# Selective-scan block: 12 of 32 states turned through ScalarE and TensorE, 13 products with C on GpSimd

## The chip, the cores and the metric

One core of one Trainium2 chip runs the kernel. The metric is device time in microseconds for one launch, the median of three runs.

## The reference

For each of 32 rows (512 tokens, 256 channels): layernorm, a selective scan with 16 states forwards and one with 16 states backwards, an expert FFN that gates the sum, and a residual.

```python
def _selective_scan(x, x_proj_w, dt_proj_w, dt_proj_b, A_log, Dp):
    A = -jnp.exp(A_log)
    dbc = jnp.einsum('bld,nd->bln', x, x_proj_w)
    delta, Bm, Cm = jnp.split(dbc, [DT_RANK, DT_RANK + D_STATE], axis=-1)
    delta = jax.nn.softplus(jnp.einsum('blr,dr->bld', delta, dt_proj_w) + dt_proj_b)
    deltaA = jnp.exp(delta[..., None] * A)
    BX = delta[..., None] * Bm[:, :, None, :] * x[..., None]
...
    _, hs = jax.lax.associative_scan(comb, (deltaA, BX), axis=1)
    y = jnp.einsum('blds,bls->bld', hs, Cm)
    return y + Dp * x
...
x = L0_attn_x                      # (32, 512, 256)
xn = _layernorm(x, axis=-1)
s = scan(xn) + reversed scan(reversed xn)
g = _silu(xn + 0.3 * (FFN of the row's expert, 256 -> 512 -> 256, then Wo))
x = x + s * g
```

## The kernel before

A loop runs over the 32 rows, and each row takes 32 steps, one for each state of the forward and then of the backward direction; a tile of a step is 128 partitions x 1024 elements (two halves of the channels x 512 tokens). In every step ScalarE computes the decay exp(delta*A), the product bx = dx*B is formed, VectorE scans (L788), the state is multiplied with C (hc), and TensorE adds hc to the sum in PSUM (L1022). In 24 steps GpSimd forms bx from a B broadcast by DMA (L446); in the other 8, the turned ones, ScalarE scales dx in token-major layout by a column of B (L555) and TensorE transposes the result into the PSUM slot of that step (L997). In 22 steps VectorE multiplies with C, after TensorE has broadcast it into one shared PSUM tile (L766, L1005); in 10 steps GpSimd does it, three steps late (L434). The projections, delta and the FFN of the next row are spread over the same steps and share one PSUM bank (fps) that ScalarE or VectorE empties. Each engine runs its own fixed order of instructions, tied to the others by semaphores; the scan of step s needs the state slot of step s-4 to be free, and a decay in PSUM needs the scan of two steps before to be over.

Of the kernel before, what the change touches and what calls it, by code (L numbers as in the profile page):

```python
# [5 lines left out]
def mamba_moe_block(nc, x, xw_f, dtw_f, dtb_f, alog_f, d_f, xw_b, dtw_b, dtb_b, alog_b, d_b,  # L6
# [15 lines left out]
    P = 128  # L22
# [10 lines left out]
    HSLOTS = 4  # L33
    BRING, CRING, C_AHEAD = 8, 5, 2
    TSLOTS = 2

    MEAN, SCALE, SHIFT, NORM = 0, 1, 4, 6
    TRANS, XNT, PROJECT, HIGH, LOW = (6, 7), (8, 9), (8, 9), 11, 12
    B_TURN, B_COPY = 11, 13
    EXPAND, ABS = (14, 15, 21, 22), (16, 17, 23, 24)  # L40
    EXP, LN, SQUARE, RATIO = (18, 25), (19, 26), (20, 27), (21, 28)
    LOG1P, STEPSIZE, DX = (25, 36), (27, 39), (28, 43)
    DX_TURN, DX_COPY = (28, 29, 44, 45), (30, 31, 46, 47)
    FFN_IN, HIDDEN, GELU = (16, 16, 17, 17, 18, 18, 19, 19), (18, 19, 20, 21), 31
    FFN_OUT, GATE = (31, 31, 32, 32, 34, 34, 35, 35), (35, 38)
    SILU, Y_OUT, Y_RESIDUAL = 10, 1, 5

    TURNED, SCALED_AT, TURN_LEAD = (6, 9, 12, 15, 22, 25, 28, 31), (2, 5, 8, 12, 18, 22, 25, 28), 3
    POOL_B = [s for s in range(STEPS) if s not in TURNED]
    POOL_C, C_LAG, ADD_LAG = (3, 6, 9, 12, 14, 17, 19, 22, 25, 28), 3, 2  # L50
    ON_DVE = [s for s in range(STEPS) if s not in POOL_C]
    NT, NBX, ND, NPC = len(TURNED), len(POOL_B), len(ON_DVE), len(POOL_C)
    ADDED = [s for i in range(STEPS + ADD_LAG) for s in ((i - ADD_LAG,) if i - ADD_LAG in POOL_C else ()) + ((i,) if i in ON_DVE else ())]
    EDGED = [s for s in range(STEPS) if s in TURNED and TURNED.index(s) % (NT // 2) < TSLOTS
             or s in POOL_B and (s % N < DSLOTS or s - DSLOTS in TURNED)]
# [9 lines left out]
    with ctx:  # L65
# [73 lines left out]
        btok = sb("btok", [P, 2, C, 2, N])  # L139
        dxb = sb("dxb", [P, TSLOTS, C, D])  # L140
        decay_sb = sb("decay_sb", [P, TSLOTS, DT, T])
# [119 lines left out]
        def _(sp):  # L261
# [84 lines left out]
            def load_b(row, par, j):  # L346

                wait_alone(sp, s_bx, row * NBX + j - BRING + 1)
                if j == 0:
                    wait_alone(sp, s_bstored, row * 32 + 32)  # L350
                g, n = POOL_B[j] // N, POOL_B[j] % N
                sp.dma_start(b_sb[:, j % BRING, :], b_dram[par, g, n:n + 1, :].broadcast_to([P, T])).then_inc(s_bsb[j % BRING], 16)

            def load_c(row, par, i):

                wait_alone(sp, s_hcp, row * NPC + i - CRING + 1)
                g, n = POOL_C[i] // N, POOL_C[i] % N
                sp.dma_start(c_sb[:, i % CRING, :], b_dram[par, g, N + n:N + n + 1, :].broadcast_to([P, T])).then_inc(s_csb[i % CRING], 16)

# [8 lines left out]
            def body(row, par, last):  # L368
                first, second_last = isinstance(row, int) and row == 0, isinstance(row, int) and row == NB - 2
                for i in range(NBX):  # L370
                    j = i + BRING - 1
                    if j < NBX:
                        load_b(row, par, j)
                    elif not last:
                        load_b(row + 1, 1 - par, j - NBX)
                    for s in POOL_C:
                        ahead = POOL_C.index(s) + C_AHEAD
                        if on_bx(s) == i and ahead < NPC:
                            load_c(row, par, ahead)
                        elif on_bx(s) == i and not last:  # L380
                            load_c(row + 1, 1 - par, ahead - NPC)
                    if POOL_B[i] == 8:
                        if not first:
                            store(row - 1)
                        load_residual(row)
                        if not last:
                            load_expert(row + 1)
                    if POOL_B[i] == 11 and not last:
                        if not second_last:
                            load_x(row + 2)  # L390
                        move_bc(row + 1, 1 - par)
# [6 lines left out]
        def _(pool):  # L398
# [29 lines left out]
            def times_c(row, s):  # L428

                pool.wait_ge(s_scan, row * STEPS + s + 1)  # L430
                i = on_pool(s)
                pool.wait_ge(s_csb[i % CRING], (row * (NPC // CRING) + i // CRING) * 16 + 16)
                wait(pool, s_red, added_through(row, s - RING))
                nc.gpsimd.tensor_tensor(hc[:, s % RING, :, :], hs[:, s % HSLOTS, :, :],  # L434
                                        c_sb[:, i % CRING, :].unsqueeze(1).broadcast_to([P, DT, T]), ALU.mult).then_inc(s_hcp, 1)

            def times_b(row, s):
                g, i = s // N, on_bx(s)
                pool.wait_ge(s_bsb[i % BRING], (row * (NBX // BRING) + i // BRING) * 16 + 16)
                if s % N == 0:  # L440

                    pool.wait_ge(s_dx, row * 2 + g + 1)

                used = POOL_B[i - RING]
                wait(pool, s_scan, (row if i >= RING else row - 1) * STEPS + used + 1)
                nc.gpsimd.tensor_tensor(bx[:, i % RING, :, :], dx[:, g, :, :],  # L446
# [50 lines left out]
        def _(act):  # L497
# [22 lines left out]
            def copy_xnT(row, par, k):  # L520
                act.wait_ge(s_pf, row * UNITS + k + 1)
                if k == 0:

                    wait(act, s_red, (row - 2) * STEPS + 1)
                    wait(act, s_dx, (row - 1) * 2)
# [21 lines left out]
            def scale_dx(row, par, i):  # L547
                g, n = TURNED[i] // N, TURNED[i] % N
                if i == 0:
                    act.wait_ge(s_btok, row + 1)  # L550
                if i % (NT // 2) == 0:
                    act.wait_ge(s_dxT, row * 4 + g * 2 + 2)
                wait(act, s_bxT, row * NT + i - TSLOTS + 1)
                for c in range(C):
                    A(dxb[:, i % TSLOTS, c, :], dxT[:, g, c, :], ACT.Copy, scale=btok[:, par, c, g, n:n + 1]).then_inc(s_dxb, 1)  # L555

# [44 lines left out]

            def front(row, par, s):
                if s == SCALE:
                    normalise_scale(row)
                if s == NORM:
                    normalise(row)
                if s in XNT:
# [7 lines left out]
                if s in ABS:  # L615
                    absolute(row, par, ABS.index(s))
                if s in EXP:
                    exp_abs(row, EXP.index(s))
# [4 lines left out]
                if s in LN:  # L623
                    log_one_plus(row, LN.index(s))
                if s in HIDDEN:
                    hidden(row, HIDDEN.index(s))
                if s == GELU:
# [39 lines left out]
            A(lexp[:, :], router_ps[0:NB, 384:384 + NE], ACT.Exp, bias=lneg[:, :], accum_out=lsum[:, :]).then_inc(s_ra, 1)  # L667
            for s in range(NORM + 1, XNT[1] + 1):
                front(0, 0, s)

            for s in range(XNT[1] + 1, STEPS):
                front(0, 0, s)
            act.preload_act_table_set(exp_ln)
            def make_decay(row, par, s):
# [3 lines left out]
                if s in TURNED:  # L678
                    i = TURNED.index(s)
                    used = TURNED[i - TSLOTS]  # L680
                    wait(act, s_scan, (row if i >= TSLOTS else row - 1) * STEPS + used + 1)
                    to = decay_sb[:, i % TSLOTS, :, :]
# [15 lines left out]
            def body(row, par, last):  # L698
                for s in range(STEPS):
                    if s + DSLOTS < STEPS:  # L700
                        make_decay(row, par, s + DSLOTS)
# [16 lines left out]
        def _(dve):  # L718
# [50 lines left out]
            def scan(row, s):  # L769
                g, n = s // N, s % N  # L770
                u = slice(None) if g == 0 else slice(None, None, -1)
                if s in TURNED:
                    i = TURNED.index(s)
                    dve.wait_ge(s_bxT, row * NT + i + 1)
                    data, factor = dps[s % DSLOTS][:, :, :], decay_sb[:, i % TSLOTS, :, :]
                else:
                    i = on_bx(s)
                    dve.wait_ge(s_bx, row * NBX + i + 1)
                    data, factor = bx[:, i % RING, :, :], dps[s % DSLOTS][:, :, :]
# [104 lines left out]
        def _(pe):  # L884
# [105 lines left out]
            def turn_bx(row, i):  # L990
# [4 lines left out]
                for k in range(DT):  # L995
                    for c in range(C):
                        ins = nc.tensor.transpose(dps[s % DSLOTS][:, k, c * P:(c + 1) * P],  # L997
                                                  dxb[:, i % TSLOTS, c, k * P:(k + 1) * P], ident[:, :])
                ins.then_inc(s_bxT, 1)
# [6 lines left out]

            def skip_term(row, par):

                wait(pe, s_yg, row)
                for c in range(C):  # L1010
                    for k in range(DT):
                        M(yps[:, c, k * P:(k + 1) * P], xnT[:, par, k, c * P:(c + 1) * P], dskip_diag[:, k, :],
                          start=(c % 2 == 0 and k == 0), stop=False, skip_group_check=True)

# [83 lines left out]
            def body(row, par, last):  # L1098
                for s in range(STEPS):
# [4 lines left out]
                    if s + TURN_LEAD in TURNED:  # L1104
                        turn_bx(row, TURNED.index(s + TURN_LEAD))
                    if s == 0:
                        skip_term(row, par)
                    if s - ADD_LAG in POOL_C:
# [34 lines left out]
```

## Time and profile before

| | before |
|---|---|
| time, median of 3 runs | 3502.25 us (3498.01 to 3502.28) |
| profiled execution | 3496.35 us, span 3494.6 us |
| VectorE (DVE) busy | 3210.3 us, 92% |
| GpSimd (POOL) busy | 3084.2 us, 88% |
| ScalarE (ACT) busy | 2744.9 us, 79% |
| TensorE (PE) busy | 2468.6 us, 71% |
| DVE scan, L788 | 768 x 2275 ns and 256 x 2280 ns |
| DVE product with C, L766 | 704 x 1201 ns |
| POOL product with B, L446 | 768 x 2380 ns |
| POOL product with C, L434 | 320 x 2370 ns |
| ACT scaling of dx, L555 | 1024 x 495 ns |
| PE adding hc to the sum, L1022 | 8192 x 289 ns |

A share is that of the whole span, in which the start-up of the first row is included. An instruction's own time overlaps with that of the next one on its engine, so a row's cost is read from start to start where it can be. Counts divided by 32 are the instructions of one row.

### The profile page before, as it was taken

Reading aid. Unit: us, or ns where it says so; the run is one execution under the profiler, and the core shown is the slowest. Engines: PE = TensorE matmul, PEld = TensorE weight load, DVE = VectorE, ACT = ScalarE, POOL = GpSimd, SP = SyncE. Lnnn points to the kernel's source line nnn. Section 1 sums busy time; section 2 is a strip of 40 time slices with the busy share of each in tenths; the row PEclk is TensorE's granted clock in tenths of the full one; section 3 lists DMA queues with packets and bytes.
Section 4 is the critical chain, followed back from the end, with each engine's and each line's share of the span. In section 5 each row is a group of like instructions: output and inputs, shape, how many; then the busy total and the mean of one; then the engine's idle time right before and its main releaser. Section 6 shows DMA issues by size and latency. Waiting matters only on the chain. (4 is left out here: it accounts for less than half of the span.)

```text
span 3494.6 us, 45779 instructions
## 1 busy us (share of the span) xinstructions
PE 2468.6 (71%) x14614; PEld 1928.5 (55%) x14614; DVE 3210.3 (92%) x2155; ACT 2744.9 (79%) x4954; POOL 3084.2 (88%) x1454
## 2 busy tenths in 40 slices
PE   7677777677677677677677776776776776776775
PEld 4455555555555555555555555555555555555655
DVE  2799999999999999999999999999999999999998
ACT  3777887787887787887788877878877878877885
POOL 0889998989998999989999989899989899889997
PEclk8899999999999999999999999999999999999898
DMA  5333334434334433334333443343344343343331
GB/s 167 113 104 125 98 118 126 124 98 122 110 120 128 121 102 113 117 120 128 105 121 98 122 128 123 100 124 105 118 125 126 97 117 116 117 131 116 101 109 56
DMA packets 277958, 402.35 MB, mean 115 GB/s; under 512 B 45515, under 2 KB 120020, under 8 KB 277716
## 3 DMA queue, kind: packets, MB, share of 16 engines
q1 hardware_dynamic: 277716, 399.42, 37.6%
q8 instruction: 116, 1.90, 0.2%
q14 instruction: 126, 1.03, 0.1%
HBM read 357.37 MB, written 25.18 MB: 109 GB/s over the span
## 5 line engine op out<-in xcount | busy, mean ns | idle before, releaser
L446 POOL TENSOR_TENSOR bx<-dx,b_sb 128x1024 f32<-128x1024 f32 x768 | 1806.1, 2380 | 5.1 <-DVE hs L788 5.0
L788 DVE TENSOR_TENSOR_SCAN hs<-decay,bx 128x1024 f32<-128x1024 f32 x768 | 1726.2, 2275 | 48.2 <-ACT decay L689 39.9
L692 ACT ACTIVATE decay<-delta,rate 128x512 f32<-128x512 f32 (+1 forms) x1536 | 992.6, 678 | 432.1 <-DVE hs L788 431.2
L1022 PE MATMUL y<-ident,hc 128*128 128x128 f32 x8192 | 1116.4, 289 | 187.3 <-DVE hc L766 186.1
L1022 PEld LDWEIGHTS y<-ident,hc 128*128 128x128 f32 x8192 | 1003.0, 149 | 305.8 <-DVE hc L766 242.0
L766 DVE TENSOR_TENSOR hc<-hs,c 128x1024 f32<-128x1024 f32 x704 | 845.3, 1201 | 177.7 <-issue 102.5
L434 POOL TENSOR_TENSOR hc<-hs,c_sb 128x1024 f32<-128x1024 f32 x320 | 758.5, 2370 | 262.8 <-DVE hs L788 260.4
L1005 PE MATMUL c<-dbc,selector 128*128 128x512 f32 x704 | 394.1, 560 | 415.0 <-DVE hc L766 415.0
L788 DVE TENSOR_TENSOR_SCAN hs<-decay_sb,decay 128x1024 f32<-128x1024 f32 x256 | 583.7, 2280 | 0.0
L1005 PEld LDWEIGHTS c<-dbc,selector 128*128 128x128 f32 x704 | 136.8, 194 | 549.2 <-DVE hc L766 500.1
L555 ACT ACTIVATE dxb<-dxT,btok 128x256 f32<-128x256 f32 x1024 | 433.5, 495 | 0.0
L997 PE MATMUL decay<-ident,dxb 128*128 128x128 f32 x2048 | 277.5, 280 | 143.0 <-DVE hs L788 143.0
L997 PEld LDWEIGHTS decay<-ident,dxb 128*128 128x128 f32 x2048 | 232.2, 144 | 216.4 <-ACT dxb L555 131.8
L692 ACT ACTIVATE decay_sb<-delta,rate 128x512 f32<-128x512 f32 (+1 forms) x512 | 338.3, 709 | 0.0
L951 PE MATMUL front<-xnT,w_sb 128*128 128x512 f32 x512 | 262.5, 637 | 104.0 <-ACT hT L590 95.5
L966 PE MATMUL front<-w2o_sb,hT 128*128 128x256 f32 x1024 | 249.3, 387 | 28.4 <-ACT hT L594 28.4
L966 PEld LDWEIGHTS front<-w2o_sb,hT 128*128 128x128 f32 x1024 | 190.5, 197 | 55.7 <-issue 35.2
L421 POOL TENSOR_TENSOR lg<-lg,ex 128x1024 f32<-128x1024 f32 x64 | 152.6, 2385 | 63.8 <-ACT lg L584 63.8
L689 ACT ACTIVATE decay<-eps 128x1 f32<-128x1 f32 x320 | 55.2, 173 | 194.3 <-DVE hs L788 194.3
L951 PEld LDWEIGHTS front<-xnT,w_sb 128*128 128x128 f32 x512 | 90.0, 196 | 202.6 <-ACT hT L590 123.0
L417 POOL TENSOR_TENSOR dx<-delta,xnT 128x1024 f32<-128x1024 f32 x64 | 152.1, 2376 | 0.1
L426 POOL TENSOR_TENSOR delta<-lg,delta 128x1024 f32<-128x1024 f32 x64 | 151.8, 2372 | 0.1
(127 smaller groups left out, 2239.2 us busy)
## 6 DMA issues: line engine op xcount, KB each, us to landing
b_sb<-b_scratch SPq DMA_DIRECT2D x768, 256.0 KB, 3.4
c_sb<-b_scratch SPq DMA_DIRECT2D x320, 256.0 KB, 4.5
xin<-in_L_attn_x_dram SPq DMA_DIRECT2D x32, 512.0 KB, 5.0
w_sb<-in_L_ffn_W_dram SPq DMA_DIRECT2D x32, 512.0 KB
w2o_sb<-w2o_scratch SPq DMA_DIRECT2D x32, 512.0 KB
xres<-in_L_attn_x_dram SPq DMA_DIRECT2D x32, 512.0 KB, 5.3
out_dram<-og SPq DMA_DIRECT2D x32, 512.0 KB, 4.3
dbc<-high SPq DMA_DIRECT2D x64, 128.0 KB, 2.3
```

The source lines that it names most:

```text
L421: nc.gpsimd.tensor_tensor(lg[:, :, :], lg[:, :, :], ex[:, g, :, :], ALU.mult).then_inc(s_log1p, 1)
L434: nc.gpsimd.tensor_tensor(hc[:, s % RING, :, :], hs[:, s % HSLOTS, :, :], c_sb[:, i % CRING, :].unsqueeze(1).broadcast_to([P, DT, T]), ALU ...
L446: nc.gpsimd.tensor_tensor(bx[:, i % RING, :, :], dx[:, g, :, :], b_sb[:, i % BRING, :].unsqueeze(1).broadcast_to([P, DT, T]), ALU.mult).th ...
L555: A(dxb[:, i % TSLOTS, c, :], dxT[:, g, c, :], ACT.Copy, scale=btok[:, par, c, g, n:n + 1]).then_inc(s_dxb, 1)
L692: A(to[:, k, cols], delta[:, g * (1 + par), k, cols], ACT.Exp, scale=rate[:, g, k, n:n + 1]).then_inc(s_decay, 1)
L766: V.tensor_tensor(hc[:, s % RING, :, :], hs[:, s % HSLOTS, :, :], cps[:, :].unsqueeze(1).broadcast_to([P, DT, T]), ALU.mult).then_inc(s_hc, 1)
L788: V.tensor_tensor_scan(hs[:, s % HSLOTS, :, :].rearrange("p k t -> p (k t)")[:, u], factor.rearrange("p k t -> p (k t)")[:, u], data.rearr ...
L951: ins = M(fps[:, :], w1_sb[:, k, j * P:(j + 1) * P], xnT[:, par, k, :], start=(k == 0), stop=(k == DT - 1))
L966: M(to, hT[:, j, c * P:(c + 1) * P], w2o_sb[:, j, :], start=(j == 0), stop=False)
L997: ins = nc.tensor.transpose(dps[s % DSLOTS][:, k, c * P:(c + 1) * P], dxb[:, i % TSLOTS, c, k * P:(k + 1) * P], ident[:, :])
L1005: M(cps[:, :], selector[:, N + n:N + n + 1].broadcast_to([P, P]), dbc[:, par, g, :], start=True, stop=True).then_inc(s_cps, 1)
L1022: ins = M(yps[:, c, k * P:(k + 1) * P], hc[:, s % RING, k, c * P:(c + 1) * P], ident[:, :], start=False, stop=(s == ADDED[-1]), is_transpo ...
```

## The change

Turned steps grow from 8 to 12 (8 in the first half of a row, 4 in the second), so GpSimd forms bx in 20 steps, not 24. GpSimd's products with C grow from 10 to 13, so VectorE has 19, not 22, and they run four steps late instead of three. dxb gets three slots; the ring of B tiles shrinks from 8 to 6, and rings now count through rows. The first products of the skip term are spread over steps 0, 1, 2 and 4. The FFN's input units stand at every second step, the backward delta chain two to three steps later, and ScalarE empties the shared bank (function drain) ahead of the step's decay instead of behind it.

```diff
--- before.py
+++ after.py
@@ -31,27 +31,29 @@
     RING = 4
     DSLOTS = 2
     HSLOTS = 4
-    BRING, CRING, C_AHEAD = 8, 5, 2
-    TSLOTS = 2
+    BRING, CRING, C_AHEAD = 6, 5, 3
+    TSLOTS, XSLOTS = 2, 3
 
     MEAN, SCALE, SHIFT, NORM = 0, 1, 4, 6
     TRANS, XNT, PROJECT, HIGH, LOW = (6, 7), (8, 9), (8, 9), 11, 12
     B_TURN, B_COPY = 11, 13
-    EXPAND, ABS = (14, 15, 21, 22), (16, 17, 23, 24)
-    EXP, LN, SQUARE, RATIO = (18, 25), (19, 26), (20, 27), (21, 28)
+    EXPAND, ABS = (14, 15, 24, 25), (16, 17, 26, 27)
+    EXP, LN, SQUARE, RATIO = (18, 27), (19, 28), (20, 29), (21, 30)
     LOG1P, STEPSIZE, DX = (25, 36), (27, 39), (28, 43)
     DX_TURN, DX_COPY = (28, 29, 44, 45), (30, 31, 46, 47)
-    FFN_IN, HIDDEN, GELU = (16, 16, 17, 17, 18, 18, 19, 19), (18, 19, 20, 21), 31
+    FFN_IN, HIDDEN, GELU = (16, 16, 18, 18, 20, 20, 22, 22), (18, 20, 22, 24), 31
     FFN_OUT, GATE = (31, 31, 32, 32, 34, 34, 35, 35), (35, 38)
-    SILU, Y_OUT, Y_RESIDUAL = 10, 1, 5
-
-    TURNED, SCALED_AT, TURN_LEAD = (6, 9, 12, 15, 22, 25, 28, 31), (2, 5, 8, 12, 18, 22, 25, 28), 3
+    SILU, Y_OUT, Y_RESIDUAL = 12, 1, 5
+    SKIP = {0: ((0, 0), (2, 0)), 1: ((0, 1), (1, 0), (1, 1), (2, 1)), 4: ((3, 0), (3, 1))}
+
+    TURNED, SCALED_AT, TURN_LEAD = (5, 6, 8, 9, 11, 13, 14, 15, 22, 24, 28, 30), (0, 2, 3, 4, 5, 7, 9, 10, 17, 19, 23, 25), 3
     POOL_B = [s for s in range(STEPS) if s not in TURNED]
-    POOL_C, C_LAG, ADD_LAG = (3, 6, 9, 12, 14, 17, 19, 22, 25, 28), 3, 2
+    POOL_C, C_LAG, ADD_LAG = (2, 4, 5, 7, 9, 10, 11, 12, 16, 18, 20, 26, 27), 4, 2
     ON_DVE = [s for s in range(STEPS) if s not in POOL_C]
     NT, NBX, ND, NPC = len(TURNED), len(POOL_B), len(ON_DVE), len(POOL_C)
     ADDED = [s for i in range(STEPS + ADD_LAG) for s in ((i - ADD_LAG,) if i - ADD_LAG in POOL_C else ()) + ((i,) if i in ON_DVE else ())]
-    EDGED = [s for s in range(STEPS) if s in TURNED and TURNED.index(s) % (NT // 2) < TSLOTS
+    FIRST_TURNED = [next(i for i, s in enumerate(TURNED) if s >= g * N) for g in range(2)]
+    EDGED = [s for s in range(STEPS) if s in TURNED and TURNED.index(s) - FIRST_TURNED[s // N] < TSLOTS
              or s in POOL_B and (s % N < DSLOTS or s - DSLOTS in TURNED)]
     EPS = 1e-5
 
@@ -137,7 +139,7 @@
         dx = sb("dx", [P, 2, DT, T])
         dxT = sb("dxT", [P, 2, C, D])
         btok = sb("btok", [P, 2, C, 2, N])
-        dxb = sb("dxb", [P, TSLOTS, C, D])
+        dxb = sb("dxb", [P, XSLOTS, C, D])
         decay_sb = sb("decay_sb", [P, TSLOTS, DT, T])
         w1_sb = sb("w1_sb", [P, DT, F])
         w2o_sb = sb("w2o_sb", [P, FT, D])
@@ -349,13 +351,17 @@
                 if j == 0:
                     wait_alone(sp, s_bstored, row * 32 + 32)
                 g, n = POOL_B[j] // N, POOL_B[j] % N
-                sp.dma_start(b_sb[:, j % BRING, :], b_dram[par, g, n:n + 1, :].broadcast_to([P, T])).then_inc(s_bsb[j % BRING], 16)
+                a = (row * NBX + j) % BRING
+                sp.dma_start(b_sb[:, a, :], b_dram[par, g, n:n + 1, :].broadcast_to([P, T])).then_inc(s_bsb[a], 16)
 
             def load_c(row, par, i):
 
                 wait_alone(sp, s_hcp, row * NPC + i - CRING + 1)
+                if i < C_AHEAD:
+                    wait_alone(sp, s_bstored, row * 32 + 32)
                 g, n = POOL_C[i] // N, POOL_C[i] % N
-                sp.dma_start(c_sb[:, i % CRING, :], b_dram[par, g, N + n:N + n + 1, :].broadcast_to([P, T])).then_inc(s_csb[i % CRING], 16)
+                a = (row * NPC + i) % CRING
+                sp.dma_start(c_sb[:, a, :], b_dram[par, g, N + n:N + n + 1, :].broadcast_to([P, T])).then_inc(s_csb[a], 16)
 
             load_expert(0)
             load_x(1)
@@ -379,13 +385,13 @@
                             load_c(row, par, ahead)
                         elif on_bx(s) == i and not last:
                             load_c(row + 1, 1 - par, ahead - NPC)
-                    if POOL_B[i] == 8:
+                    if POOL_B[i] == 10:
                         if not first:
                             store(row - 1)
                         load_residual(row)
                         if not last:
                             load_expert(row + 1)
-                    if POOL_B[i] == 11 and not last:
+                    if POOL_B[i] == 16 and not last:
                         if not second_last:
                             load_x(row + 2)
                         move_bc(row + 1, 1 - par)
...
@@ -521,7 +527,7 @@
                 act.wait_ge(s_pf, row * UNITS + k + 1)
                 if k == 0:
 
-                    wait(act, s_red, (row - 2) * STEPS + 1)
+                    wait(act, s_red, (row - 1) * STEPS)
                     wait(act, s_dx, (row - 1) * 2)
                 A(xnT[:, par, k, :], fps[:, :], ACT.Copy).then_inc(s_xnT, 1)
 
@@ -548,11 +554,11 @@
                 g, n = TURNED[i] // N, TURNED[i] % N
                 if i == 0:
                     act.wait_ge(s_btok, row + 1)
-                if i % (NT // 2) == 0:
+                if i in FIRST_TURNED:
                     act.wait_ge(s_dxT, row * 4 + g * 2 + 2)
-                wait(act, s_bxT, row * NT + i - TSLOTS + 1)
+                wait(act, s_bxT, row * NT + i - XSLOTS + 1)
                 for c in range(C):
-                    A(dxb[:, i % TSLOTS, c, :], dxT[:, g, c, :], ACT.Copy, scale=btok[:, par, c, g, n:n + 1]).then_inc(s_dxb, 1)
+                    A(dxb[:, (row * NT + i) % XSLOTS, c, :], dxT[:, g, c, :], ACT.Copy, scale=btok[:, par, c, g, n:n + 1]).then_inc(s_dxb, 1)
 
             def absolute(row, par, q):
                 g, k = q // DT, q % DT
@@ -599,11 +605,8 @@
                 wait(act, s_yg, row)
                 A(gate[:, :, :], zz[:, :, :], ACT.Silu).then_inc(s_gate, 1)
 
-            def front(row, par, s):
-                if s == SCALE:
-                    normalise_scale(row)
-                if s == NORM:
-                    normalise(row)
+            def drain(row, par, s):
+
                 if s in XNT:
                     copy_xnT(row, par, XNT.index(s))
                 if s == HIGH:
@@ -614,6 +617,14 @@
                     copy_dxT(row, DX_COPY.index(s))
                 if s in ABS:
                     absolute(row, par, ABS.index(s))
+                if s in HIDDEN:
+                    hidden(row, HIDDEN.index(s))
+
+            def front(row, par, s):
+                if s == SCALE:
+                    normalise_scale(row)
+                if s == NORM:
+                    normalise(row)
                 if s in EXP:
                     exp_abs(row, EXP.index(s))
                 if s in SQUARE:
@@ -622,8 +633,6 @@
                     ratio(row, RATIO.index(s))
                 if s in LN:
                     log_one_plus(row, LN.index(s))
-                if s in HIDDEN:
-                    hidden(row, HIDDEN.index(s))
                 if s == GELU:
                     gelu(row)
 
@@ -665,10 +674,8 @@
             act.preload_act_table_set(exp_ln)
             act.wait_ge(s_rv, 6)
             A(lexp[:, :], router_ps[0:NB, 384:384 + NE], ACT.Exp, bias=lneg[:, :], accum_out=lsum[:, :]).then_inc(s_ra, 1)
-            for s in range(NORM + 1, XNT[1] + 1):
-                front(0, 0, s)
-
-            for s in range(XNT[1] + 1, STEPS):
+            for s in range(NORM + 1, STEPS):
+                drain(0, 0, s)
                 front(0, 0, s)
             act.preload_act_table_set(exp_ln)
             def make_decay(row, par, s):
...
@@ -697,6 +704,9 @@
 
             def body(row, par, last):
                 for s in range(STEPS):
+                    drain(row, par, s + STEPS)
+                    if not last:
+                        drain(row + 1, 1 - par, s)
                     if s + DSLOTS < STEPS:
                         make_decay(row, par, s + DSLOTS)
                     elif not last:
...
@@ -1004,13 +1014,13 @@
                 g, n = s // N, s % N
                 M(cps[:, :], selector[:, N + n:N + n + 1].broadcast_to([P, P]), dbc[:, par, g, :], start=True, stop=True).then_inc(s_cps, 1)
 
-            def skip_term(row, par):
-
-                wait(pe, s_yg, row)
-                for c in range(C):
-                    for k in range(DT):
-                        M(yps[:, c, k * P:(k + 1) * P], xnT[:, par, k, c * P:(c + 1) * P], dskip_diag[:, k, :],
-                          start=(c % 2 == 0 and k == 0), stop=False, skip_group_check=True)
+            def skip_term(row, par, s):
+
+                if s == 0:
+                    wait(pe, s_yg, row)
+                for c, k in SKIP[s]:
+                    M(yps[:, c, k * P:(k + 1) * P], xnT[:, par, k, c * P:(c + 1) * P], dskip_diag[:, k, :],
+                      start=(c % 2 == 0 and k == 0), stop=False, skip_group_check=True)
 
             def add_state(row, s):
                 if s in POOL_C:
@@ -1103,8 +1113,8 @@
                         broadcast_c(row + 1, 1 - par, 0)
                     if s + TURN_LEAD in TURNED:
                         turn_bx(row, TURNED.index(s + TURN_LEAD))
-                    if s == 0:
-                        skip_term(row, par)
+                    if s in SKIP:
+                        skip_term(row, par, s)
                     if s - ADD_LAG in POOL_C:
                         add_state(row, s - ADD_LAG)
                     if s in ON_DVE:
```

## Rows read from the trace of the kernel before

**Rows 1.** Busy time by engine in a stretch of about one row.

```profile
core 0: us, PE busy (x) PEld busy (x) DVE busy (x) ACT busy (x) POOL busy (x), PEclk, DMA share, GB/s
1105.00:1210.00 105.00, 74.24 (x447) 57.84 (x445) 98.98 (x66) 84.38 (x154) 95.45 (x46) 0.95 0.37 115
```

**Rows 2.** Groups of instructions by line, from 1000 to 2000 us.

```profile
L766 DVE TENSOR_TENSOR hc<-hs,c 128x1024 f32<-128x1024 f32 x208 | 249.8, 1201 | 52.0 <-issue 32.9 <-PE c L1005 19.1
...
L434 POOL TENSOR_TENSOR hc<-hs,c_sb 128x1024 f32<-128x1024 f32 x96 | 227.5, 2370 | 76.4 <-DVE hs L788 75.8
```

**Rows 3.** Timeline of DVE, then of ACT: start us, us, instruction.

```profile
1560.95 1.20 DVE L766 TENSOR_TENSOR hc<-hs,c 128x1024 f32<-128x1024 f32 x1
1562.06 2.28 DVE L788 TENSOR_TENSOR_SCAN hs<-decay_sb,decay 128x1024 f32<-128x1024 f32 x1
...
1557.04 1.70 ACT L555 ACTIVATE dxb<-dxT,btok 128x256 f32<-128x256 f32 x4
1558.64 0.19 ACT L689 ACTIVATE decay_sb<-eps 128x1 f32<-128x1 f32 x1
```

More of the change, by code:

```diff
@@ L430, in times_c @@
                 pool.wait_ge(s_scan, row * STEPS + s + 1)
-                i = on_pool(s)
-                pool.wait_ge(s_csb[i % CRING], (row * (NPC // CRING) + i // CRING) * 16 + 16)
+                i = row * NPC + on_pool(s)
+                pool.wait_ge(s_csb[i % CRING], i // CRING * 16 + 16)
                 wait(pool, s_red, added_through(row, s - RING))
@@ L437, in times_b @@
             def times_b(row, s):
-                g, i = s // N, on_bx(s)
-                pool.wait_ge(s_bsb[i % BRING], (row * (NBX // BRING) + i // BRING) * 16 + 16)
+                g, i = s // N, row * NBX + on_bx(s)
+                pool.wait_ge(s_bsb[i % BRING], i // BRING * 16 + 16)
                 if s % N == 0:
                     pool.wait_ge(s_dx, row * 2 + g + 1)
-                used = POOL_B[i - RING]
-                wait(pool, s_scan, (row if i >= RING else row - 1) * STEPS + used + 1)
+                used = i - RING
+                wait(pool, s_scan, used // NBX * STEPS + POOL_B[used % NBX] + 1)
                 nc.gpsimd.tensor_tensor(bx[:, i % RING, :, :], dx[:, g, :, :],
@@ L678, in make_decay @@
                 if s in TURNED:
-                    i = TURNED.index(s)
-                    used = TURNED[i - TSLOTS]
-                    wait(act, s_scan, (row if i >= TSLOTS else row - 1) * STEPS + used + 1)
+                    i = row * NT + TURNED.index(s)
+                    used = i - TSLOTS
+                    wait(act, s_scan, used // NT * STEPS + TURNED[used % NT] + 1)
                     to = decay_sb[:, i % TSLOTS, :, :]
@@ L772, in scan @@
                 if s in TURNED:
-                    i = TURNED.index(s)
-                    dve.wait_ge(s_bxT, row * NT + i + 1)
+                    i = row * NT + TURNED.index(s)
+                    dve.wait_ge(s_bxT, i + 1)
                     data, factor = dps[s % DSLOTS][:, :, :], decay_sb[:, i % TSLOTS, :, :]
                 else:
-                    i = on_bx(s)
-                    dve.wait_ge(s_bx, row * NBX + i + 1)
+                    i = row * NBX + on_bx(s)
+                    dve.wait_ge(s_bx, i + 1)
                     data, factor = bx[:, i % RING, :, :], dps[s % DSLOTS][:, :, :]
@@ L997, in turn_bx @@
                         ins = nc.tensor.transpose(dps[s % DSLOTS][:, k, c * P:(c + 1) * P],
-                                                  dxb[:, i % TSLOTS, c, k * P:(k + 1) * P], ident[:, :])
+                                                  dxb[:, (row * NT + i) % XSLOTS, c, k * P:(k + 1) * P], ident[:, :])
                 ins.then_inc(s_bxT, 1)
```

## Prediction

> VectorE bounds the kernel where the change acts. In a row of 105 us it is busy for 98.98 us, against 95.45 us on GpSimd and 84.38 us on ScalarE [rows 1]. Its idle time stands almost wholly ahead of the product with C, 52.0 us in 1000 us or about 5.5 us in a row, and is caused by TensorE's broadcast of C coming late [rows 2].
>
> The change takes three of these products from VectorE in every row. From start to start one costs 1562.06 - 1560.95 = 1.11 us [rows 3], so VectorE loses 3.3 us of work and has 95.7 us left. GpSimd gives up four products with B and takes three with C, all near 2.37 us [rows 2], so it falls to 93.1 us; the fourth step of lag lets it wait less for scans, which took 76.4 us of the 1000. ScalarE gets four more scalings of 1558.64 - 1557.04 = 1.60 us each [rows 3] and rises by 6.4 us to 90.8 us.
>
> All engines then fit into a row of about 102 us. If VectorE's idle time stayed as it is, a row would save 3.3 us, and 32 rows 107 us, which gives 3395 us. I take back some 0.6 us a row, because eight of the twelve scalings fall into steps 0 to 10, where ScalarE also has the normalisation and SiLU with its two table loads, while four scans in a row (steps 10 to 13) follow each other without a product between them: there a decay can come late, with only two steps of buffer. Emptying the shared bank earlier should give some of TensorE's delay back, but I don't count it. That makes about 3415 us.
>
> The strongest way to the other side: ScalarE's work in the first half of a row and its early waits for the shared bank hold up each decay, every scan waits for it, and the added idle exceeds the 3.3 us saved by 0.7 us a row, for 3525 us.
>
> I predict 3415 us, with a range of 3365 to 3480 us, and chances of 0.83 for faster, 0.06 for no change and 0.11 for slower.

## The result and the profile after

The kernel after the change takes 3356.3 us (median of 4 runs, 3351.6 to 3361.26) against 3500.13 us before: the ratio is 0.959, with a 95% interval of 0.9573 to 0.9606. That is 143.8 us less. It is faster, as forecast, but by more than the forecast range allowed (3365 to 3480 us).

The page after, its line of span, its part 1 and the groups of part 5 that answer to the table of before (columns: line, engine, operation, out<-in, count | busy us, mean ns of one | idle us before, releaser):

```profile
span 3349.7 us, 47861 instructions
PE 2571.1 (77%) x15542; PEld 2055.5 (61%) x15542; DVE 3109.2 (93%) x2059; ACT 2909.8 (87%) x5370; POOL 3010.5 (90%) x1422
L452 POOL TENSOR_TENSOR bx<-dx,b_sb 128x1024 f32<-128x1024 f32 x640 | 1514.5, 2386 | 75.9 <-DVE hs L798 75.3
L440 POOL TENSOR_TENSOR hc<-hs,c_sb 128x1024 f32<-128x1024 f32 x416 | 983.2, 2376 | 7.3 <-DVE hs L798 7.3
L776 DVE TENSOR_TENSOR hc<-hs,c 128x1024 f32<-128x1024 f32 x608 | 728.3, 1198 | 38.2 <-PE c L1015 32.4
```

VectorE's and GpSimd's large instructions became neither faster nor slower: 1198 ns against 1201 ns for VectorE's product, 2376 and 2386 ns against 2370 and 2380 ns on GpSimd. For them only counts and waits changed. The scan is line 798 now, the product with C line 776, VectorE's low part of the projection line 746.

The length of a row is best read from an instruction that runs once in it. VectorE's `low` gives it, here in the timeline of the kernel before and then of the kernel after (start us, us, instruction), each time 17 rows apart:

```profile
1418.86 0.68 DVE L736 TENSOR_TENSOR low<-front,high 128x512 fp32r<-128x512 f32 x1
...
3218.35 0.68 DVE L736 TENSOR_TENSOR low<-front,high 128x512 fp32r<-128x512 f32 x1
```

```profile
1459.90 0.67 DVE L746 TENSOR_TENSOR low<-front,high 128x512 fp32r<-128x512 f32 x1
...
3183.72 0.67 DVE L746 TENSOR_TENSOR low<-front,high 128x512 fp32r<-128x512 f32 x1
```

(3218.35 - 1418.86) / 17 = 105.85 us before, (3183.72 - 1459.90) / 17 = 101.40 us after. The difference of 4.45 us, 32 times, is 142 us, so nearly the whole gain lies in the repeated row.

Where VectorE waited in one row before is seen in its timeline (the bracket is the idle time before the instruction and what ended it):

```profile
1124.38 2.29 DVE L788 TENSOR_TENSOR_SCAN hs<-decay,bx 128x1024 f32<-128x1024 f32 x1 [0.27 <-issue]
1128.30 1.22 DVE L766 TENSOR_TENSOR hc<-hs,c 128x1024 f32<-128x1024 f32 x1 [1.63 <-PE c L1005]
1132.00 1.22 DVE L766 TENSOR_TENSOR hc<-hs,c 128x1024 f32<-128x1024 f32 x1 [0.28 <-PE c L1005]
1160.27 1.22 DVE L766 TENSOR_TENSOR hc<-hs,c 128x1024 f32<-128x1024 f32 x1 [0.65 <-issue]
...
1178.51 1.22 DVE L766 TENSOR_TENSOR hc<-hs,c 128x1024 f32<-128x1024 f32 x1 [3.04 <-issue]
```

The five waits add up to 5.87 us, and VectorE's work in a row is 105.85 - 5.87 = 99.98 us. Three products less leave 99.98 - 3.33 = 96.65 us, so VectorE idles for 101.40 - 96.65 = 4.75 us in a row of the kernel after. The trace bears this out: the nine rows that start between 1050 and 1870 us have waits of 3.9 to 5.8 us, 4.75 us in the mean. One of them has 4.44 us, and 3.30 us of that are seen here:

```profile
1155.76 4.46 DVE L798 TENSOR_TENSOR_SCAN hs<-decay_sb,decay 128x1024 f32<-128x1024 f32 x2 [0.58 <-issue]
1162.17 2.29 DVE L798 TENSOR_TENSOR_SCAN hs<-decay_sb,decay 128x1024 f32<-128x1024 f32 x1 [0.83 <-issue]
...
1184.20 2.29 DVE L798 TENSOR_TENSOR_SCAN hs<-decay_sb,decay 128x1024 f32<-128x1024 f32 x1 [1.24 <-ACT decay_sb L699]
1215.82 1.22 DVE L776 TENSOR_TENSOR hc<-hs,c 128x1024 f32<-128x1024 f32 x1 [0.65 <-PE c L1015]
```

The large waits of before, 3.04 and 1.63 us ahead of products, are gone, and smaller ones stand ahead of scans, two of them under "issue". ScalarE's timeline shows whose they are:

```profile
1156.92 1.28 ACT L606 ACT_TABLE_LOAD   x1
1158.21 1.06 ACT L606 ACTIVATE gate<-zz 128x1024 f32<-128x1024 f32 x1
1159.29 1.28 ACT L723 ACT_TABLE_LOAD   x1
...
1160.76 1.32 ACT L699 ACTIVATE decay_sb<-delta,rate 128x512 f32<-128x512 f32 x2
```

The scan at 1162.17 starts 0.09 us after the decay that began at 1160.76 and took 1.32 us. That decay stood behind SiLU and its two table loads. The same holds for all 29 waits ahead of scans that stand under "issue" from 1000 to 2000 us: each scan starts 0.08 to 0.14 us after a decay on ScalarE has ended.

### The profile page after: what moved, and what is told of

It reads as the page before. It is cut to its first block and busy times, and to the rows that moved or that the text cites. A ratio compares the mean times of both kernels' runs of the same rounds, so it can differ in the third digit from the quotient of the medians.

```text
span 3349.7 us, 47861 instructions
## 1 busy us (share of the span) xinstructions
PE 2571.1 (77%) x15542; PEld 2055.5 (61%) x15542; DVE 3109.2 (93%) x2059; ACT 2909.8 (87%) x5370; POOL 3010.5 (90%) x1422
## 5 line engine op out<-in xcount | busy, mean ns | idle before, releaser
L452 POOL TENSOR_TENSOR bx<-dx,b_sb 128x1024 f32<-128x1024 f32 x640 | 1514.5, 2386 | 75.9 <-DVE hs L798 75.3
L798 DVE TENSOR_TENSOR_SCAN hs<-decay,bx 128x1024 f32<-128x1024 f32 x640 | 1457.1, 2279 | 53.5 <-ACT decay L696 40.1
L440 POOL TENSOR_TENSOR hc<-hs,c_sb 128x1024 f32<-128x1024 f32 x416 | 983.2, 2376 | 7.3 <-DVE hs L798 7.3
L798 DVE TENSOR_TENSOR_SCAN hs<-decay_sb,decay 128x1024 f32<-128x1024 f32 x384 | 864.8, 2273 | 76.9 <-issue 37.8
L699 ACT ACTIVATE decay<-delta,rate 128x512 f32<-128x512 f32 (+1 forms) x1280 | 827.2, 683 | 64.0 <-DVE hs L798 63.5
L776 DVE TENSOR_TENSOR hc<-hs,c 128x1024 f32<-128x1024 f32 x608 | 728.3, 1198 | 38.2 <-PE c L1015 32.4
L561 ACT ACTIVATE dxb<-dxT,btok 128x256 f32<-128x256 f32 x1536 | 651.1, 497 | 0.0
L1007 PE MATMUL decay<-ident,dxb 128*128 128x128 f32 x3072 | 443.7, 292 | 248.9 <-DVE hs L798 244.4
L1007 PEld LDWEIGHTS decay<-ident,dxb 128*128 128x128 f32 x3072 | 367.1, 149 | 363.7 <-issue 269.4
L699 ACT ACTIVATE decay_sb<-delta,rate 128x512 f32<-128x512 f32 (+1 forms) x768 | 506.2, 715 | 0.0
```

The costliest lines, as they stand in the source:

```text
L561: A(dxb[:, (row * NT + i) % XSLOTS, c, :], dxT[:, g, c, :], ACT.Copy, scale=btok[:, par, c, g, n:n + 1]).then_inc(s_dxb, 1)
L699: A(to[:, k, cols], delta[:, g * (1 + par), k, cols], ACT.Exp, scale=rate[:, g, k, n:n + 1]).then_inc(s_decay, 1)
L776: V.tensor_tensor(hc[:, s % RING, :, :], hs[:, s % HSLOTS, :, :], cps[:, :].unsqueeze(1).broadcast_to([P, DT, T]), ALU.mult).then_inc(s_hc, 1)
L798: V.tensor_tensor_scan(hs[:, s % HSLOTS, :, :].rearrange("p k t -> p (k t)")[:, u], factor.rearrange("p k t -> p (k t)")[:, u], data.rearr ...
```

## The experiments

Six kernels were run. Theory A is that the waits for TensorE in the kernel before have local causes that the retiming takes away, each worth its length, while VectorE's work sets the rest. Theory B is that moving the products makes the gain and that a wait taken away at one place comes back at another.

### The skip term spread, nothing else (skip_spread_alone)

```diff
+    SKIP = {0: ((0, 0), (2, 0)), 1: ((0, 1), (1, 0), (1, 1), (2, 1)), 4: ((3, 0), (3, 1))}
...
-                    if s == 0:
-                        skip_term(row, par)
+                    if s in SKIP:
+                        skip_term(row, par, s)
```

with the new skip_term and the wait of copy_xnT from the change, in the kernel before. By this table the eight products stand at steps 0, 1 and 4 (two, four and two of them), here and in the change itself; none stands at step 2.

> The kernel before, with only the skip term changed: its eight products stand at steps 0, 1, 2 and 4 instead of all at step 0. Theory A (the stall ahead of step 2's product with C, 3.04 us in a row, was caused by the skip term's burst between two broadcasts of C, and the retiming is a large part of the gain): the stall goes, 32 x 3.04 = 97 us less, about 3403 us. Theory B (the moves of products between engines make the gain, and a stall of TensorE that is taken away at one place comes back at the next): under 30 us less, 3470 to 3500 us, with the idle time of VectorE found ahead of another product.

Measured: 3482.26 us against 3499.2 us (ratio 0.9949, 0.9932 to 0.9966), 17 us less. The 3.04 us shrank to 1.66 us, but the wait at the FFN's input units grew from 1.63 to 2.95 us. VectorE's timeline of this kernel (the second line is from the next row):

```profile
1174.38 1.22 DVE L767 TENSOR_TENSOR hc<-hs,c 128x1024 f32<-128x1024 f32 x1 [1.66 <-issue]
...
1231.38 1.22 DVE L767 TENSOR_TENSOR hc<-hs,c 128x1024 f32<-128x1024 f32 x1 [2.95 <-PE c L1006]
```

TensorE's timeline tells why. The same pair of FFN units (four records), after an equal idle time, first in the kernel before and then in this one:

```profile
1228.96 1.98 PE L951 MATMUL front<-xnT,w_sb 128*128 128x512 f32 x4 [3.06 <-ACT hT L590]
```

```profile
1224.92 3.37 PE L952 MATMUL front<-xnT,w_sb 128*128 128x512 f32 x4 [3.06 <-ACT hT L591]
```

The busy times by stretch, first before and then this kernel, have the granted clock in the column ahead of the DMA share (third from the end): 1.00 against 0.66.

```profile
1229.00:1233.00 4.00, 4.00 (x15) 2.25 (x16) 3.21 (x2) 4.00 (x8) 4.00 (x3) 1.00 0.37 112
```

```profile
1225.00:1229.00 4.00, 4.00 (x12) 2.08 (x12) 3.15 (x2) 2.81 (x5) 4.00 (x3) 0.66 0.31 102
```

So theory A's price for this piece falls, and B holds here: 97 us expected, 17 us measured. The wait was for a burst of TensorE's work, and part of it at TensorE's lower clock; with the burst spread, the lower clock fell on the next one. That the clock moved is seen at this place; why it moved isn't shown. Most rows still take 105.8 to 106.1 us and have as much idle time as before, 5.8 to 6.1 us in those read. The profiled execution, 10 us shorter than before, has its gain in 7 of the 30 rows behind the first, which took only 103.0 to 104.7 us.

### The skip term in one piece in the kernel after (skip_in_one)

```diff
-    SKIP = {0: ((0, 0), (2, 0)), 1: ((0, 1), (1, 0), (1, 1), (2, 1)), 4: ((3, 0), (3, 1))}
+    SKIP = {0: tuple((c, k) for c in range(4) for k in range(2))}
```

> The kernel after, with only the skip term put back as one piece at step 0. Theory A: a stall of about 3 us in a row comes back ahead of step 2's or step 1's product, 32 x 3.04 = 97 us more, about 3450 us (step 2's product is GpSimd's here, so the stall may fall on another product and be smaller: 3400 us at least). Theory B: at most 20 us more, under 3380 us.

Measured: 3383.67 us, 27 us more than the kernel after. The largest single wait in a row is one of 1.76 us ahead of VectorE's zz, for the FFN's output that TensorE had late. This lies between the theories; spreading the skip term is worth 27 us here and 17 us in the kernel before.

### The retiming alone (retimed_alone)

```diff
-    TURNED, SCALED_AT, TURN_LEAD = (5, 6, 8, 9, 11, 13, 14, 15, 22, 24, 28, 30), (0, 2, 3, 4, 5, 7, 9, 10, 17, 19, 23, 25), 3
+    TURNED, SCALED_AT, TURN_LEAD = (6, 9, 12, 15, 22, 25, 28, 31), (2, 5, 8, 12, 18, 22, 25, 28), 3
-    POOL_C, C_LAG, ADD_LAG = (2, 4, 5, 7, 9, 10, 11, 12, 16, 18, 20, 26, 27), 4, 2
+    POOL_C, C_LAG, ADD_LAG = (3, 6, 9, 12, 14, 17, 19, 22, 25, 28), 3, 2
```

> The kernel after, with the 8 turned states, the 10 products on GpSimd and the three steps' lag of the kernel before; all else as after. VectorE's work is again about 99.9 us a row. Theory A: the stalls of 3.04 us (skip term) and 1.63 + 0.28 us (FFN units in pairs) are gone, 32 x 4.95 = 158 us less than before at most, so 3340 to 3400 us, and the moves of the change are worth little on top. Theory B: the moves bring 32 x 3.33 = 107 us and the retiming the other 37 us, so about 3460 us.

Measured: 3443.08 us against 3499.2 us (ratio 0.9841, 0.9824 to 0.9857), 56 us less, with a row of 104.22 us (17 rows by the starts of `low`, as in all that follow). That is nearer to B's 3460 us; A's range missed it by 43 us. The waits of 3.04 and 1.63 us are not in it, but others are, the largest 1.76, 1.13 and 0.94 us. VectorE's two largest entries from 1000 to 2000 us (us in total, times, longest us), to be held against the 52.0 us ahead of products and 2.7 us ahead of scans of the kernel before:

```profile
DVE hs L798 <- issue: 18.8, 19, 1.1
DVE hc L776 <- issue: 15.6, 15, 1.8
```

With 2.0 us more ahead of products and 1.5 us more ahead of scans, the retiming alone took the waits ahead of products from 52.0 to 17.6 us and put those ahead of scans up from 2.7 to 20.3 us.

### The moves alone (moves_alone)

```diff
-    EXPAND, ABS = (14, 15, 24, 25), (16, 17, 26, 27)
-    EXP, LN, SQUARE, RATIO = (18, 27), (19, 28), (20, 29), (21, 30)
+    EXPAND, ABS = (14, 15, 21, 22), (16, 17, 23, 24)
+    EXP, LN, SQUARE, RATIO = (18, 25), (19, 26), (20, 27), (21, 28)
...
-    FFN_IN, HIDDEN, GELU = (16, 16, 18, 18, 20, 20, 22, 22), (18, 20, 22, 24), 31
+    FFN_IN, HIDDEN, GELU = (16, 16, 17, 17, 18, 18, 19, 19), (18, 19, 20, 21), 31
...
-    SILU, Y_OUT, Y_RESIDUAL = 12, 1, 5
-    SKIP = {0: ((0, 0), (2, 0)), 1: ((0, 1), (1, 0), (1, 1), (2, 1)), 4: ((3, 0), (3, 1))}
+    SILU, Y_OUT, Y_RESIDUAL = 10, 1, 5
+    SKIP = {0: tuple((c, k) for c in range(4) for k in range(2))}
```

and drain is called behind make_decay and scale_dx.

> The kernel after, with the retiming undone: skip term in one piece at step 0, the FFN units, the backward delta chain and SiLU at the steps of the kernel before, the copies of the shared bank behind the step's decay. The 12 turned states and 13 products on GpSimd at four steps' lag stay. Theory A: VectorE's 3.33 us a row are saved but the stalls of TensorE stay or grow, since TensorE now has four more sets of transposes: 3400 to 3500 us. Theory B: 3350 to 3400 us.

Measured: 3600.79 us against 3499.2 us (ratio 1.0292, 1.0274 to 1.0309): 102 us slower than before, outside both theories' ranges. VectorE's waits in a row:

```profile
1129.93 0.69 DVE L745 TENSOR_TENSOR low<-front,high 128x512 fp32r<-128x512 f32 x1 [4.91 <-ACT projected L541]
1155.78 1.22 DVE L775 TENSOR_TENSOR hc<-hs,c 128x1024 f32<-128x1024 f32 x1 [3.18 <-PE c L1014]
1160.70 2.29 DVE L797 TENSOR_TENSOR_SCAN hs<-decay_sb,decay 128x1024 f32<-128x1024 f32 x1 [1.50 <-PE decay L1006]
1163.58 1.22 DVE L775 TENSOR_TENSOR hc<-hs,c 128x1024 f32<-128x1024 f32 x1 [0.59 <-PE c L1014]
1193.36 1.22 DVE L775 TENSOR_TENSOR hc<-hs,c 128x1024 f32<-128x1024 f32 x1 [1.02 <-PE c L1014]
...
1209.86 0.69 DVE L751 SCALAR_TENSOR_TENSOR zz<-front,xn 128x512 f32<-128x512 f32 x1 [1.31 <-PE front L977]
```

They add up to 12.51 us, more than twice those of before: 4.91 us for a copy by ScalarE and 7.60 us for TensorE. The row is (3314.39 - 1457.55) / 17 = 109.23 us by the starts of `low`, so VectorE's work is 96.72 us, as forecast. ScalarE's timeline ahead of that copy, `projected`:

```profile
1122.21 1.70 ACT L561 ACTIVATE dxb<-dxT,btok 128x256 f32<-128x256 f32 x4
1123.93 1.28 ACT L606 ACT_TABLE_LOAD   x1
1125.22 1.06 ACT L606 ACTIVATE gate<-zz 128x1024 f32<-128x1024 f32 x1
1126.30 1.28 ACT L722 ACT_TABLE_LOAD   x1
1127.60 1.33 ACT L699 ACTIVATE decay_sb<-delta,rate 128x512 f32<-128x512 f32 x2
1128.84 0.57 ACT L538 ACTIVATE high<-front 128x512 fp32r<-128x512 f32 x1
1129.31 0.58 ACT L541 ACTIVATE projected<-front 128x512 f32<-128x512 f32 x1
```

ScalarE runs without a gap, and scaling, SiLU and a decay all stand ahead of `projected`. VectorE waits for it in its own order, so the scans behind it wait too.

### SiLU back at step 10 (silu_at_10)

```diff
-    SILU, Y_OUT, Y_RESIDUAL = 12, 1, 5
+    SILU, Y_OUT, Y_RESIDUAL = 10, 1, 5
```

> The kernel after, with only SiLU (1.06 us and two table loads of 1.28 us) put back from step 10's old place, that is at step 10 instead of 12, so that on ScalarE it runs ahead of the copies of the shared bank at step 11. Theory C (the whole of the 4.91 us that VectorE waited for ScalarE's copy 'projected' with the moves alone is due to SiLU's place): that wait comes back at 3 to 4.9 us in a row, 3450 to 3515 us. Theory D (the wait came from the copies standing behind the decays, or from the FFN's and the skip term's places delaying the rows ahead, and SiLU's place is minor): under 30 us more, 3355 to 3385 us.

Measured: 3440.16 us against 3497.74 us (ratio 0.9836, 0.9819 to 0.9852), 84 us more than the kernel after. The wait is back, in VectorE's timeline:

```profile
1187.62 0.69 DVE L746 TENSOR_TENSOR low<-front,high 128x512 fp32r<-128x512 f32 x1 [3.41 <-ACT projected L541]
```

Theory C names the right wait, in its range of 3 to 4.9 us, but the time is 10 us short of its range, as other waits of the row got shorter. Theory D is out: SiLU's place alone is worth 84 us.

### Three products back to VectorE (products_back)

```diff
-    POOL_C, C_LAG, ADD_LAG = (2, 4, 5, 7, 9, 10, 11, 12, 16, 18, 20, 26, 27), 4, 2
+    POOL_C, C_LAG, ADD_LAG = (2, 5, 7, 9, 11, 12, 16, 18, 20, 27), 4, 2
```

> The kernel after, with three of GpSimd's thirteen products with C given back to VectorE (steps 4, 10 and 26), so that VectorE has 22 as before; the 12 turned states, the lag of four and all the retiming stay. Theory A (VectorE's work, 3 x 1.11 us in a row, sets the length of a row once the stalls are held down): 32 x 3.33 = 107 us more, about 3463 us. Theory E (GpSimd, which gets 7.1 us in a row lighter here, or ScalarE set the length of a row in the kernel after, and the products mattered little): under 50 us more, 3360 to 3400 us.

Measured: 3386.65 us against 3497.74 us (ratio 0.9687, 0.967 to 0.9703), only 30 us more than the kernel after. Theory A's 107 us falls; the size is that of theory E. All of VectorE's waits from 1000 to 2000 us, first of this kernel and then of the kernel after (us in total, times, longest us):

```profile
DVE hs L798 <- ACT decay_sb L699: 11.2, 9, 1.2
DVE hc L776 <- PE c L1015: 5.4, 3, 1.9
DVE hc L776 <- issue: 4.6, 7, 0.7
DVE hs L798 <- ACT decay L699: 0.7, 1, 0.7
...
DVE hs L798 <- issue: 0.3, 1, 0.3
```

```profile
DVE hs L798 <- issue: 15.4, 29, 1.0
DVE hs L798 <- ACT decay_sb L699: 9.9, 8, 1.2
DVE hc L776 <- PE c L1015: 9.9, 9, 1.6
DVE zz L752 <- PE front L978: 5.2, 11, 0.6
DVE hs L798 <- POOL hc L440: 2.5, 2, 1.2
DVE hs L798 <- POOL bx L452: 1.5, 1, 1.5
DVE hc L776 <- DVE hs L798: 1.4, 3, 0.5
DVE hs L798 <- ACT decay L699: 1.3, 2, 0.7
DVE hc L776 <- issue: 0.7, 1, 0.7
```

With 22 products VectorE waits for 22.6 us in 1000, or 2.3 us in a row of 102.42 us. With 19 it has 3.33 us less to do and waits for 4.75 us. The waits that come in are those ahead of the scans of steps 13 and 15, of up to 0.58 and 0.83 us, behind SiLU and soon behind the place of step 10's product; those for TensorE's FFN output; and a few for GpSimd. Of the two engines that E named, GpSimd ends only 4.0 us of the 47.8 us of waits in 1000 us of the kernel after. ScalarE ends 26.6 us: 9.9 and 1.3 us by name, and the 15.4 us under "issue", whose scans all start right behind one of its decays.

## Why the prediction was right in its direction and too small in its size

**What made the kernel faster.** VectorE, the busiest engine before and after (944 and 950 us of 1000; GpSimd 911 and 924, ScalarE 809 and 890), does less work in a row and waits less. Its row fell from 105.85 to 101.40 us by two things: 3.33 us of work left it with the three products with C, and its idle time fell from 5.87 to 4.75 us instead of growing. The change has two halves. One is the moves: four more turned states, and three more products with C on GpSimd, four steps late. The other is the retiming: the skip term spread over steps 0, 1 and 4, the FFN's input units at every second step, the backward delta chain later, SiLU at step 12 instead of 10, and the shared bank emptied ahead of the decay. Neither half does this alone. With the moves but the old timing the kernel took 3600.8 us, 102 us more than before; with the new timing but the old shares of work it took 3443.1 us, 56 us less; with both, 3356.3 us, 144 us less. The moves save VectorE 3.33 us in a row, and on the old timing they put its waits up from 5.87 to 12.51 us; the retiming takes 7.8 us of a row of 109.23 us away again.

**VectorE as the busiest engine, and 1.11 us for a product: right. VectorE as the bound: only in part.** VectorE's work in a row fell by the 3.33 us forecast, from 99.98 to 96.65 us, which with the waits of 4.75 us read in nine rows makes up the row of 101.40 us (the 95.7 us of the prediction were read from a window of 105 us, 0.85 us short of a row), and the product still takes 1198 ns. But the sum took each microsecond of VectorE's work as a microsecond of the row. With the three products given back in the kernel after, 3.33 us more work made the row just 1.02 us longer.

**"If VectorE's idle time stayed as it is": the step that failed.** The prediction kept the old idle time of about 5.5 us, added 0.6 us for late decays and declined to count what the retiming gives back. The right term was 1.1 us less than the 5.87 us of before, and it is the net of two larger ones. Waits ahead of products with C fell from 52.0 to 12.0 us in 1000 us, or from 5.5 to 1.2 us in a row: this is what the sum put at nothing. Waits ahead of scans rose from 2.7 to 30.6 us, or from 0.3 to 3.1 us in a row, and 2.7 us of that ended with a decay of ScalarE, against the 0.6 us counted. Waits for TensorE's FFN output added 0.5 us.

```profile
DVE hs L788 <- issue: 2.7, 10, 0.3
```

This line has all waits ahead of scans from 1000 to 2000 us in the kernel before (us in total, times, longest us). In the kernel after they are 11.2 us that end with ScalarE's decay by name, 15.4 us under "issue", whose scans all start right behind a decay of ScalarE, and 4.0 us that end with GpSimd. That the first term comes from the retiming is seen with the retiming alone, where the waits ahead of products are 17.6 us in 1000 us, 1.8 us in a row; with the moves alone they are 42.3 us, 4.6 us in a row. In one row the two largest of the old ones were 3.04 us behind the skip term and 1.63 us at the FFN's paired units. The sum was short by (0.6 + 1.1) x 32 = 54 us of the 59 us between 3415 and 3356 us. The range was too narrow on this side as well: 3365 us left only 30 us below the 3395 us of the saved work, or 0.9 us a row for all that the retiming gives back.

**The agreement of the work term hides an exchange.** 3.33 us x 32 = 107 us isn't what the three products bring on the path. With them given back to VectorE in the kernel after, it took 3386.7 us, just 30 us more, because the row then had 2.3 us of waits instead of 4.75 us. With the new timing in place, a row falls from 104.22 to 102.42 us when four more states are turned, the lag goes to four and GpSimd's ten products stand at other steps, with VectorE's work unchanged, and to 101.40 us when three products go as well. Taking work from the busiest engine paid for less than a third of its length here, since ScalarE, TensorE and GpSimd then had to be that much earlier at each step: in 1000 us VectorE's waits rose from 22.6 to 47.8 us, and 26.6 us of the 47.8 us ended with ScalarE.

**The lateness of ScalarE: right place, too low a price, and the larger danger missed.** The prediction saw that eight scalings, the normalisation and SiLU meet in the first half of a row, just where several scans follow each other without a product (it counted four, of steps 10 to 13; the trace has five, up to step 14), and gave late decays 0.6 us. In the kernel after, VectorE does wait there, 0.58 and 0.83 us in one row, and the second of these scans starts 0.09 us after ScalarE has ended the decay behind SiLU. All waits that end with a decay come to 2.7 us in a row. The larger danger was not a decay but a copy. With the old timing, ScalarE reached its copy of the projection 4.91 us too late in each row, since scaling, SiLU with its two table loads and a decay stood ahead of it, and VectorE held the next scans behind the instruction that needed the copy. SiLU moved from step 12 back to step 10 in the kernel after cost 84 us by itself and brought 3.41 to 3.70 us of this wait back. The Trainium skill, in "PSUM — Partial Sum Buffer", section "Engine vs sequencer instructions", calls the queues of ScalarE, VectorE and GpSimd strictly first in, first out. The trace agrees, with all of VectorE stopped for 4.91 us by an operation of 0.69 us.

**The strongest way to the other side was real, but only in part by its mechanism.** The prediction had a slower kernel at 3525 us, by ScalarE's load in the first half of a row and waits around the shared bank, with 0.7 us a row more than was saved. With the moves but without the retiming it came out at 3600.8 us, by 3.4 us a row. Of VectorE's 12.51 us of waits in a row there, 4.91 us were for ScalarE's copy out of the shared bank and 7.60 us for TensorE; by the profile none ended with a decay of ScalarE, which the prediction had named. The retiming, which the prediction took for a small extra, is what kept the change from it.

**What a table switch costs.** In ScalarE's timeline the next instruction starts 1.29 or 1.30 us after the start of a table load. The Trainium skill, in "ScalarE: Activation LUTs", section "What ACT_TABLE_LOAD costs", gives 1283 ns for the load and about 2.66 us with a drain for every switch. The load takes 1.28 us here too, but with the moves alone two switches and a SiLU of 1.06 us between them take 3.67 us from 1123.93 to 1127.60 us, not 6.4 us, and the measurement decides.

**What stays open.** Of the 7.8 us that the retiming is worth in a row once the moves are made, SiLU's place accounts for 84 / 32 = 2.6 us and the skip term's for 27 / 32 = 0.9 us, each by putting it back alone in the kernel after. The rest lies in the FFN units at every second step, the later delta chain and the copies of the shared bank ahead of the decay, which were not told apart; nor was the lag of four steps measured apart from the four turned states. The slots and rings of tiles that the change resized (three slots for dxb, six for B) are in both halves, so their share isn't known either. These shares depend on the order in which parts are put back.

## What to carry to other kernels

When work leaves the busiest engine of a loop, price its waits as well as its work: the other engines must deliver earlier, and here only 30 us of 107 us stayed. Where engines run fixed orders with little buffer between them, list what stands ahead of each small copy that the bounding engine waits for; moving one SiLU behind such a copy was worth 84 us, more than three moved products. A retiming that comes with a rebalancing deserves a term of its own in the sum, taken from the list of waits in one period.

## What was unexpected about the hardware

A wait that hangs on TensorE's burst moves with its clock. In the kernel before, TensorE was idle for 4.01 us ahead of one broadcast of C and the skip term. The granted clock then read 0.65 from 1168 to 1172 us and 0.50, the lower of its two levels (1.2 and 2.4 GHz), from 1172 to 1176 us, and sixteen records of the skip term took 3.62 us. With the skip term spread, FFN units ran at a granted 0.66 that had run at 1.00, after an equal idle time of 3.06 us, and took 3.37 us instead of 1.98 us. So of the 3.04 us that spreading was to save in a row, 1.38 us were saved at their place and 1.32 us lost again at the FFN in the row read here, and over the whole run 17 us were left of 97 us. That idle time sends TensorE to its lower clock is also what the Trainium skill says, in "TensorE: Matmul & The Clock Gate", section "What's actually happening". The clock after the gap of 4.01 us agrees, while the two gaps of 3.06 us, one with the full clock behind it and one without, show that a gap's length alone doesn't decide.

The clock also bears on what three products are worth. In the kernel after, eight records of the FFN's output took 3.75 us from 1018.29 us, at a granted 0.50 behind an idle time of 2.50 us; with the three products back on VectorE they took 1.97 us from 1130.73 us, at 1.00 behind 1.60 us. VectorE's waits for that output are 5.2 us in 1000 us of the kernel after, and none are left with the products back. How much of the 30 us between the two kernels is due to it wasn't measured apart.

GpSimd and VectorE, both busy for over 90% of a row on tiles of 128x1024, took 2376 and 1198 ns for a product with C, as before (2370 and 1201 ns), though GpSimd has three more of them in a row.
